# Negated maxima turned and added to the scores on TensorE, for the third and fourth group of heads

### Which function is being tuned?

```python
x = x + xattn(ctx, layernorm(x))        # a = softmax(ctx @ ln(x).T), over the 128 rows; + a.T @ ctx
x = x + attn(layernorm(x))              # the part the change is in
x = x + ffn(layernorm(x))               # x W.T + b + (x V_r) C.T

def attn(x):                            # T = 128, 16 heads of 16 columns, causal
    q, k, v = split(x @ w_attn + b_attn)
    att = (q k.T) / sqrt(16)            # per head, 128 x 128
    att = softmax(where(causal, att, -inf))
    return (att v, heads side by side) @ w_proj + b_proj
```

### What does the change do?

For groups three and four VectorE writes the negated maxima into every sixteenth column of a zeroed 128 x 128 tile (`max_pad`); TensorE turns the tile, VectorE copies it to SBUF (`max_t`), and TensorE adds it to the scores in PSUM: a product of the turned maxima with a 0/1 column (`parity`) spread over 128 columns. ScalarE then takes each group's exponents in one operation, from PSUM. VectorE sums the fourth group's rows. The fourth group's exponents are turned together and copied by ScalarE. The values lie in two banks, the product that puts x1_bias into `x2_ps` stands further back in TensorE's queue, and some small PSUM tiles have moved.

```diff
+            pool.memset(max_pad[:], 0.0).then_inc(max_pads_ready, 1)
...
-        rstd_spread = bank[3][:, 3 * P:4 * P]
+        rstd_spread = bank[2][:, 3 * P:4 * P]
+        turn_second = [bank[5][:, 0:P], bank[3][:, 2 * P:3 * P]]
...
-        v_ps = bank[7]
-        exp_t_ps = [bank[0], bank[2], bank[5]]
-        exp_t_ends = [bank[0], bank[2]]
+        v_ps = banks[:, 6:8, 0:P]
+        exp_t_ps = [bank[0], bank[2], bank[5], bank[0]]
+        max_t_ps = bank[1][:, 2 * P:3 * P]
...
-            def values(c):
-                return pe.matmul(v_ps[:, 0:D], normed_t[:, c, :], wv_sb[:, c, :], start=(c == 0),
-                                 stop=(c == DC - 1), skip_group_check=True)
+            def values(half):
+                for c in range(DC):
+                    last = pe.matmul(v_ps[:, half, :], normed_t[:, c, :], wv_sb[:, c, half * P:(half + 1) * P],
+                                     start=False, stop=(c == DC - 1), skip_group_check=True)
+                return last
...
             values(0)
-            values(1)
-            pe.wait_ge(x1_bias_ready, 1)
-
-            pe.matmul(x2_ps, ident[:], x1_bias[:], start=True, stop=False, skip_group_check=True).then_inc(v_ready, 1)
+            values(1).then_inc(v_ready, 1)
...
-            def turn_end(h):
...
+            def turn_maxima(j):
+
+                pe.wait_ge(pad_max_ready, j - 1)
+                if j == GROUPS - 1:
+                    pe.wait_ge(max_t_copied, 1)
+                pe.transpose(max_t_ps, max_pad[:, j - 2, :], ident[:]).then_inc(max_turned, 1)
+
+            def shift_scores(j):
+
+                pe.wait_ge(max_t_copied, j - 1)
+                for e in range(2):
+                    for i in range(2):
+                        rows = slice(64 * (j - 2) + 32 * i, 64 * (j - 2) + 32 * i + 32)
+                        last = pe.matmul(head_scores[j][:, i, e * P:(e + 1) * P], max_t[rows, j - 2, :],
+                                         parity[rows, e:e + 1].to_broadcast([32, P]), start=False, stop=True,
+                                         skip_group_check=True)
+                last.then_inc(shifted_ready, 1)
 
             turn_exps(0)
+            turn_maxima(2)
+            turn_maxima(3)
+            shift_scores(2)
+            pe.wait_ge(v_copied, 2)
+            shift_scores(3)
             turn_exps(1)
             pe.wait_ge(x1_bias_centred_ready, 1)
             turn_x1(0)
             turn_x1(1)
             turn_exps(2)
             spread_inverse(0)
-            turn_end(0)
-            pe.wait_ge(v_copied, 2)
+            pe.wait_ge(exp_t_copied[0], 1)
             weigh_values(0)
-            turn_end(1)
+            turn_exps(3)
+            pe.wait_ge(x1_bias_ready, 1)
+            pe.matmul(x2_ps, ident[:], x1_bias[:], start=True, stop=False, skip_group_check=True)
             weigh_values(1)
+            weigh_values(2)
             spread_inverse(1)
-            weigh_values(2)
             weigh_values(3)
...
             def exps_shifted(j):
 
-                act.wait_ge(shifted_ready, 1)
-                act.activation(head_exp[:, j], shifted[:], ACT.Exp).then_inc(head_exp_ready, 1)
+                act.wait_ge(shifted_ready, j - 1)
+                if j == GROUPS - 1:
+                    act.wait_ge(v_copied, 2)
+                act.activation(head_exp[:, j].rearrange("p (i e) k -> p i (e k)", e=2), head_scores[j], ACT.Exp)\
+                   .then_inc(head_exp_ready, 1)
...
             exps_shifted(2)
-            exps_by_head(3)
+            exps_shifted(3)
             act.wait_ge(inv_spread, 1)
             act.copy(inv_t[:, 0, :], inv_ps[0]).then_inc(inv_copied, 1)
             copy_exp_t(2)
-            act.wait_ge(exp_turned, GROUPS + 1)
-            act.copy(head_exp_t[:, GROUPS - 1, 2:HM].rearrange("p m q -> p (m q)"), exp_t_ends[1][:, 0:2 * P])\
-               .then_inc(exp_t_copied_end, 1)
+            copy_exp_t(3)
...
-            maximum_of_heads(2)
-            dve.wait_ge(head_max_ready, 4)
-            dve.tensor_tensor(shifted[:].rearrange("p (i e) k -> p i e k", e=2), by_head(head_scores[2]),
-                              head_max[:, 2, :].rearrange("p (i e) -> p i e", e=2).unsqueeze(3)
-                              .to_broadcast([P, 2, 2, P]), ALU.add).then_inc(shifted_ready, 1)
-            maximum_of_heads(3)
-            dve.wait_ge(head_exp_ready, 2)
-            dve.reciprocal(head_inv[:, 0], head_sums[:, 0]).then_inc(first_inv_ready, 1)
+            dve.wait_ge(max_pads_ready, 1)
+            padded_maximum_of_heads(2)
+            padded_maximum_of_heads(3)
+            copy_turned_maxima(2)
             dve.wait_ge(v_ready, 1)
             dve.wait_ge(pads_ready, 1)
...
+            copy_turned_maxima(3)
+            dve.wait_ge(head_exp_ready, 2)
+            dve.reciprocal(head_inv[:, 0], head_sums[:, 0]).then_inc(first_inv_ready, 1)
             copy_exp_t(0)
             copy_exp_t(1)
 
+            dve.wait_ge(head_exp_ready, GROUPS)
+            dve.tensor_reduce(head_sums[:, 1, 1, :], head_exp[:, GROUPS - 1], AX_X, ALU.add)
             dve.wait_ge(fold_step, 2)
             link(dve.tensor_reduce(head_sums[:, 1, 0, :], folded[:, :, 0:P // 4], AX_X, ALU.add))
-            dve.wait_ge(head_exp_ready, GROUPS)
             invert_second_sums()
-            dve.wait_ge(exp_turned, GROUPS)
-            dve.tensor_copy(head_exp_t[:, GROUPS - 1, 0:2].rearrange("p m q -> p (m q)"), exp_t_ends[0][:, 0:2 * P])\
-               .then_inc(exp_t_copied[GROUPS - 1], 1)
             dve.wait_ge(inv_copied, 1)
             finish_y(0)
```

More of the change, by code:

```diff
@@ L105, in perceiver_kernel @@
         head_max = sb("head_max", [P, GROUPS, HM])
-        shifted = sb("shifted", [P, HM, P])
+        max_pad = sb("max_pad", [P, 2, P])
+        max_t = sb("max_t", [P, 2, P])
         head_exp = sb("head_exp", [P, GROUPS, HM, P])
@@ L136, in perceiver_kernel @@
         low_rank_ps = bank[7]
-        k_ps, q_ps = [bank[4][:, 0:P], bank[6][:, P:2 * P]], [bank[5][:, P:2 * P], bank[7][:, 0:P]]
-        v_ps = bank[7]
-        exp_t_ps = [bank[0], bank[2], bank[5]]
-        exp_t_ends = [bank[0], bank[2]]
+        k_ps, q_ps = [bank[4][:, 0:P], bank[6][:, P:2 * P]], [bank[5][:, P:2 * P], bank[7][:, P:2 * P]]
+        v_ps = banks[:, 6:8, 0:P]
+        exp_t_ps = [bank[0], bank[2], bank[5], bank[0]]
+        max_t_ps = bank[1][:, 2 * P:3 * P]
         inv_ps = [bank[4][:, 0:P], bank[7][:, 0:P]]
@@ L189, in perceiver_kernel @@
         head_max_ready = sem("head_max_ready")
+        max_pads_ready = sem("max_pads_ready")
+        pad_max_ready = sem("pad_max_ready")
+        max_turned = sem("max_turned")
+        max_t_copied = sem("max_t_copied")
         shifted_ready = sem("shifted_ready")
         head_exp_ready = sem("head_exp_ready")
-        head_exp_half = sem("head_exp_half")
         fold_step = sem("fold_step")
@@ L195, in perceiver_kernel @@
         exp_t_copied = [sem(f"exp_t_copied{j}") for j in range(GROUPS)]
-        exp_t_copied_end = sem("exp_t_copied_end")
         y_summed = sem("y_summed")
@@ L332, in turn_centred @@
                     pe.wait_ge(centred_ready, c + 1)
-                    pe.matmul(turn[c][:, 0:P], centred[:, c * P:(c + 1) * P], ident[:], start=False, stop=True,
+                    pe.matmul(turn_second[c], centred[:, c * P:(c + 1) * P], ident[:], start=False, stop=True,
                               is_transpose=True, skip_group_check=True).then_inc(centred_turned, 1)
@@ L490, in weigh_values @@
                 pe.wait_ge(exp_t_copied[j], 1)
-                if j == GROUPS - 1:
-                    pe.wait_ge(exp_t_copied_end, 1)
                 for m in range(HM):
@@ L502, in spread_inverse @@
                   .then_inc(inv_spread, 1)
-            def turn_end(h):
[L506 to L515, removed]
-            turn_exps(0)
+            def turn_maxima(j):
[12 more added lines that the diff above has]
+                last.then_inc(shifted_ready, 1)
+            turn_exps(0)
+            turn_maxima(2)
[3 more added lines that the diff above has]
+            shift_scores(3)
             turn_exps(1)
@@ L569, in copy_centred @@
                     act.wait_ge(centred_turned, c + 1)
-                    act.copy(centred_t[:, c, :], turn[c][:, 0:P]).then_inc(centred_copied, 1)
+                    act.copy(centred_t[:, c, :], turn_second[c]).then_inc(centred_copied, 1)
             def split_rows(s):
@@ L638, in exps_by_head @@
                         act.wait_ge(head_max_ready, 2)
-                    if j == GROUPS - 1 and m == 2:
-                        act.wait_ge(v_copied, 2)
                     e = m % 2
@@ L643, in exps_by_head @@
                                           bias=head_max[:, j, m:m + 1], accum_out=head_sums[:, j // 2, j % 2, m:m + 1])
-                    if j == GROUPS - 1 and m == 1:
-                        last.then_inc(head_exp_half, 1)
                 last.then_inc(head_exp_ready, 1)
             def exps_shifted(j):
```

(28 more changed lines are left out.)

### What does the profiler show before the change?

How to read it: one execution, slowest core, us unless ns; L and a number is a source line. 1 busy time by engine, 2 the same in 40 slices (tenths; PEclk the granted TensorE clock), 3 DMA queues, 4 the chain that set the end, 5 groups by cost and what they waited for, 6 DMA issues and landing times.

```text
span 102.2 us, 2268 instructions
## 1 busy us (share of the span) xinstructions
PE 97.1 (95%) x743; PEld 86.1 (84%) x743; DVE 76.0 (74%) x217; ACT 69.8 (68%) x270; POOL 65.7 (64%) x48
## 2 busy tenths in 40 slices
PE   5899999999999999999999999999999998997990
PEld 1389999899999999999999999999999885975660
DVE  0413869949999999997778977779779748599641
ACT  5018589399999999997678666796668705589520
POOL 6406499859999999999867976679768105205020
PEclk9999999999999999999999999999999999999999
DMA  3999999999999999999999999997000000000001
GB/s 77 344 401 412 415 410 406 406 407 409 406 407 409 402 409 410 410 410 412 401 409 410 410 407 407 397 372 248 16 0 6 0 0 0 0 0 0 6 0 51
DMA packets 8746, 27.86 MB, mean 273 GB/s; under 512 B 1120, under 2 KB 1824, under 8 KB 8736
## 3 DMA queue, kind: packets, MB, share of 16 engines
q1 hardware_dynamic: 8736, 27.73, 69.2%
HBM read 27.59 MB, written 0.13 MB: 271 GB/s over the span
## 4 chain that ended last, share of the span: by engine, by line
PE 89%; ACT 3%; DVE 2%; DMA 2%; POOL 1%; issue 1%; DVEq 0%
PE bank L354 43%; PE bank L366 21%; PE bank L369 10%; ACT head_exp L642 3%; DMA x<-x_dram 2%; PE bank L375 1%; PE bank L494 1%; PE bank L438 1%; PE bank L484 1%; PE bank L555 1%; PE bank L539 1%; PE bank L421 1%; PE bank L444 1%; PE bank L535 1%; PE bank L378 1%; PE bank L513 1%
## 5 line engine op out<-in xcount | busy, mean ns | idle before, releaser
L298 POOL TENSOR_TENSOR rows_split<-rows_ring,rows_split 128x1024 fp32r<-128x1024 f32 (+1 forms) x25 | 58.5, 2342 | 16.5 <-ACT rows_split L579 16.4
L354 PE MATMUL bank<-query_t,cols_ring 128*128 128x128 f32 x392 | 47.4, 275 | 0.0
L354 PEld LDWEIGHTS bank<-query_t,cols_ring 128*128 128x128 f32 x392 | 45.6, 191 | 1.4 <-DMA cols_ring<-ctx_cols_dram 0.3
L590 ACT ACTIVATE bank<-bank,neg_max 128x128 f32<-128x128 f32 x98 | 31.8, 355 | 8.4 <-DVE neg_max L736 8.4
L366 PE MATMUL bank<-rows_split,probs 128*128 128x512 f32 x92 | 34.6, 412 | 0.0
L579 ACT CAST rows_split<-rows_ring 128x1024 fp32r<-128x1024 f32 (+1 forms) x25 | 26.3, 1052 | 8.2 <-DMA rows_ring<-ctx_rows_dram 8.2
L753 DVE SCALAR_TENSOR_TENSOR probs<-bank,inv_sums,probs 128x128 fp32r<-128x128 f32 x98 | 27.7, 345 | 0.9
L369 PE MATMUL bank<-rows_split,probs 128*128 128x256 f32 x92 | 25.5, 278 | 0.0
L736 DVE TENSOR_REDUCE neg_max<-bank 128x4 f32<-128x512 f32 (+1 forms) x25 | 16.7, 670 | 8.5 <-PE bank L354 8.5
L366 PEld LDWEIGHTS bank<-rows_split,probs 128*128 128x128 f32 x92 | 17.3, 188 | 3.0
L369 PEld LDWEIGHTS bank<-rows_split,probs 128*128 128x128 f32 x92 | 17.4, 189 | 0.0
(11 more groups left out here) (105 smaller groups left out, 65.5 us busy)
## 6 DMA issues: line engine op xcount, KB each, us to landing
cols_ring<-ctx_cols_dram SPq DMA_DIRECT2D x24, 512.0 KB, 14.8
rows_ring<-ctx_rows_dram SPq DMA_DIRECT2D x24, 512.0 KB, 15.1
wqk_sb<-w_qk_dram SPq DMA_DIRECT2D x1, 512.0 KB, 11.7
cols_ring<-ctx_cols_dram SPq DMA_DIRECT2D x1, 256.0 KB, 11.4
rows_ring<-ctx_rows_dram SPq DMA_DIRECT2D x1, 256.0 KB, 12.3
wv_sb<-w_v_dram SPq DMA_DIRECT2D x1, 256.0 KB, 11.6
wproj_sb<-w_proj_dram SPq DMA_DIRECT2D x1, 256.0 KB, 10.3
wffn_sb<-w_ffn_dram SPq DMA_DIRECT2D x1, 256.0 KB, 9.5
```

What stands on the lines that cost most here:

```text
L298: pool.tensor_tensor(rows_split[:, b, 0:n, 1, :], rows_ring[:, slot * STEP:slot * STEP + n, :], rows_split[:, b, 0:n, 0, :].bitcast(F32), ...
L354: last = pe.matmul(into[:, t * P:(t + 1) * P], cols_ring[:, slot * STEP + t, c, :], query_t[:, c, :], start=(c == 0), stop=(c == DC - 1))
L590: last = act.activation(on[:, t * P:(t + 1) * P], on[:, t * P:(t + 1) * P], ACT.Exp, bias=neg_max[:, b, t:t + 1], accum_out=sums[b][:, t:t ...
```

### How fast was the old version?

| | |
|---|---|
| median of 3 executions | 103.97 us (103.69 to 104.32) |
| the profiled execution | 103.95 us |
| its span in the profile | 102.2 us |
| PE busy | 97.1 us (95%), 743 matmuls |
| DVE busy | 76.0 us (74%) |
| ACT busy | 69.8 us (68%) |
| POOL busy | 65.7 us (64%) |
| granted TensorE clock | 1.0 |

### What happened to the run time?

Change in run time: +1.8%.

| | before | changed |
|---|---|---|
| median | 104.28 us (6 runs, 103.69 to 104.8) | 106.17 us (6 runs, 105.82 to 106.3) |
| ratio, 95% interval | | 1.0179 (1.0149 to 1.021) |
| the profiled execution, its span | 103.95, 102.2 us | 106.24, 104.3 us |
| first mask product behind the stream | 83.97 us | 84.54 us |
| second turning of exponents | 92.87 us | 94.75 us |

What follows compares the result with a forecast made beforehand. From the second turning of exponents TensorE's nearly gapless queue was taken to bound the kernel, not ScalarE. Terms +0.55 + 0.44 - 0.5 gave about +0.5 us, 103.97 to about 104.4 us, range 103.6 to 105.0.

Steps and rivals of the forecast that it cites:

- The direction: Whole kernel: slower, 103.97 to about 104.4 us; chances: faster 0.15, within 0.5% 0.41, slower 0.44.
- the delay of the second turning of exponents: TensorE's queue: the second additions end near 93.45, ahead of the turning that started at 92.87, making it 0.55 us late.
- The 0.5 us to be given back by turning the fourth group whole: TensorE: gaps around the last group's split turning (0.37 us instead of 0.22) and three more such breaks, estimated at 0.5 us.
- ScalarE's 0.8 us: ScalarE: the fourth group's exponents shrink to one operation, about 0.8 us saved, which does not set the tail.
- The start: TensorE: maxima copied near 92.3, second turn of maxima 92.5, first additions of turned maxima 93.0.
- The length: TensorE: one group's additions take 0.45 us, from sixteen 32-row products in 0.67 us, with two row blocks instead of four.
- The x1_bias product adds 0.44 us: TensorE: the product, a wait filler before, now stands in the full stretch and costs 0.44 us, as four turns take.

### Why was the prediction wrong?

The direction held, the size didn't: 104.4 us was forecast (103.6 to 105.0), 106.17 us measured. The main cause of the measured 1.9 us is the eight additions of the turned maxima: they stand in TensorE's queue ahead of the second group's turned exponents and hold up all behind them by 1.18 us. With them alone left out, the second turning of exponents started 1.18 us earlier and the kernel took 105.06 us, against 103.9 us of the kernel before on the same chip.

The step that failed most is the delay of the second turning of exponents, put at 0.55 us; it measured 1.31 us. The 0.5 us to be given back by turning the fourth group whole is the other; it measured 0.14 us. Step by step:

- *From the second turning of exponents on, TensorE's queue bounds the kernel, so ScalarE's 0.8 us does not come through.* Right. The product that puts x1_bias into PSUM, moved alone in the kernel before, cost its full 0.43 us in the trace (104.44 against 103.9 us). With the second turning placed between the two groups' additions it started 0.54 us earlier, and the first projection still came 0.25 us later than in the changed kernel.
- *The second turning comes 0.55 us late.* This step failed: it was 1.31 us. Two of its terms were too small.
    - The start. The prediction let VectorE's first copy of turned maxima end near 92.3 us, right behind the fourth group's maxima, as if TensorE had long turned the third group's. But that turn stands behind the first group's exponents in TensorE's queue. VectorE idled 0.27 us for it, and the copy was done at 93.13 us, or 92.56 on the clock of the kernel before (the stream ended 0.57 us later in the changed kernel's profile). The second turn took 0.30 us, and the additions began at 92.99 on that clock, not 92.55. That is 0.44 us.
    - The length. The sixteen passes of 32 rows took 1.19 us, 0.074 each, not 0.9 us in all. That is 0.29 us. The estimate started from the 0.042 us a pass of products with four row blocks in turn, and gave two blocks 0.056. In the trace passes of different row blocks start together as a round, and a round of two takes the same 0.11 us as a round of four; with both groups interleaved, so that four blocks follow each other, the same passes took 0.73 us.
- *The x1_bias product adds 0.44 us.* Right: 0.43 us.
- *0.5 us of gaps come back by turning the fourth group whole.* This step failed too: 0.14 us (3.63 + 0.43 - 3.92). A 0.15 us break stands wherever full products follow narrow ones: four turns take 0.59 us behind the 32-row additions or the 32-column value products, and 0.44 behind full ones; one turn takes 0.26 instead of 0.11. Behind the second turning, up to and with the change to the first projection, there are three such changes before and three after, so none was saved. What came back is 0.08 us from the first half turning (it took 0.30 us, and two more turns in one piece take 0.22), and 0.07 us at the second turning itself, which took 0.66 us where it started from a wait and takes 0.59 behind the additions.
- The sum that the traces give up to the first projection: 0.13 us of the waits for the maxima and the values, 1.18 of additions, 0.43 of the moved product, 0.14 given back: +1.60 us against the forecast +0.5. Behind it the tail was 0.07 us shorter, which can be rounding, so it holds 1.53 us.

The Trainium skill, "TensorEngine Tiling (Array Packing)", section "Key Properties", states that a change of tiling mode drains the engine. The trace agrees as far as 0.15 us more is spent at each change from narrow products to full ones; that it is spent in a drain no run here shows.

The measured ratio is worth 1.87 us, with 1.55 to 2.19 as its interval; the tail's 1.53 us is just below it. Some 0.2 us more lie outside the profiled span (time minus span: 1.73 to 1.75 us before, 1.93 after, medians), which makes 1.7 us. The kernel before with only the cleared tile added shows 1.89 us there too, so that part doesn't come from the tail, though its time is just 0.12 us longer (interval -0.07 to +0.31 us). What is left, under 0.2 us, was not traced; clearing the tile later left the ratio at 1.0181. That the stream ended 0.57 us later in the changed kernel's profile looks like chance, though no run settles it: four variants of the changed kernel reached the first mask product at 83.90 to 84.33 us, the kernel before and two variants of it at 83.97 to 84.17.

### What carries over to other kernels?

Work taken off engines that do not bound the stage is no gain if it comes back through the queue of the engine that does: price each instruction there at its full length, and ask when the first of the chain can start, behind what stands ahead of it in that queue. Price narrow products by the number of rounds, not of passes: here a round of two row blocks took as long as a round of four. Count each return to full products as a break of its own. A product that costs nothing in an idle slot costs all of itself in a full stretch; before moving one, look at whether the chain of waits runs through its new place.

### What did the runs show of the hardware?

- Sixteen passes of 32 rows and 128 columns took 0.67 us with four row blocks in turn (the scores of the heads), 0.73 us with the additions interleaved to four blocks, and 1.19 us with two: 0.042, 0.046 and 0.074 us a pass. A full pass of 128 columns takes 0.11 us (0.44 us for four). Four blocks give 2.4 to 2.6 times the rate, two give 1.5.
- In all of these the passes of different row blocks start 7 ns apart as one round. In the additions a round follows the last by about 0.11 us, whether it holds two passes or four; only the step from the first round to the second is longer, 0.21 us, as is the one into the other group's additions, 0.19 us. The row blocks of a round lie in different PSUM banks too, and the runs don't separate the two.
- The Trainium skill, "TensorE: Matmul & The Clock Gate", section "Measured speedup vs the span model", lists 3.07 times for four row tiles with 512 columns; the products here have 128 columns and stay below it.
- With the additions left out, 2.26 us of the time lay outside the profiled span (median of 7 runs), in the changed kernel 1.93 and in the kernel before 1.73 to 1.75. No run tells why.
